# Expert stage: GpSimd splits the next weights ahead of its scatter-adds, VectorE empties PSUM ahead of the last aiming

### What is the reference?

```python
B, T, C = (4, 512, 256); E, K = (8, 2); EH, SH = (512, 1024)   # here x is (4, 256, 256): N = 1024, cap = 320
kept_w, kept_pair = jax.lax.top_k(wmat, cap)
kept_tok = pair_tok[kept_pair]
xe = xf[kept_tok]
h = jax.nn.gelu(jnp.einsum('ecd,ehd->ech', xe, fc1_w) + fc1_b[:, None, :], approximate=False)
oe = jnp.einsum('ech,edh->ecd', h, fc2_w) + fc2_b[:, None, :]
contrib = oe * kept_w[..., None]
y = jnp.zeros((N, Cx), x.dtype).at[kept_tok.reshape(-1)].add(contrib.reshape(-1, Cx))
sh = jax.nn.gelu(xf @ sh1_w.T + sh1_b, approximate=False) @ sh2_w.T + sh2_b
return ((sh + y) * FC_MULT).reshape(Bx, Tx, Cx)
```

### What does the change do?

On GpSimd, the split of the second weights of expert e+2 is issued ahead of the three scatter-adds of expert e, and no longer behind them; this holds for experts 0 to 5, the last two have no such split. On VectorE, in the step of expert 6 alone, the aiming of expert 7 comes behind the second and third tile of expert 6 instead of ahead of them. In the other steps the order on VectorE stays.

```diff
@@ gpsimd @@
                 def one(i, par, left):
-                    scatter(i, par)
                     if left > 1:
                         low_of_w2(i, par + 2)
+                    scatter(i, par)
@@ vector @@
                     if left == 1:
                         low_of_h(i, par + 1)
-                        aim(i, par + 1)
                     rows_out(i, par, range(1, RT))
                     if left > 1:
                         low_of_h(i, par + 1)
+                    if left > 0:
                         aim(i, par + 1)
```

### What does the profiler show before the change?

One profiled execution on the slowest core, in us unless ns is written; L12 is line 12 of the kernel. 1 busy time (PEld: TensorE's weight loads), 2 busy tenths in 40 slices (PEclk: granted clock), 3 DMA queues, 4 the chain that ended last, 5 costly groups with the idle time before them and its releaser, 6 DMA issues. The chain is left out here.

```text
span 644.0 us, 11036 instructions
## 1 busy us (share of the span) xinstructions
PE 601.5 (93%) x3866; PEld 500.0 (78%) x3866; DVE 369.5 (57%) x1117; ACT 380.5 (59%) x756; POOL 311.7 (48%) x216
## 2 busy tenths in 40 slices
PE   7999999999999999989999999999645999999984
PEld 6889999998999899866666666678523798898974
DVE  3455554563565457317676776763448687276871
ACT  4667666664777464328888888863334507366640
POOL 4878657966696564100000110100673474258994
PEclk9999999999999999999999999999858999999996
DMA  7947774676542500010111111602031032358623
GB/s 259 396 160 195 202 183 145 169 186 174 166 152 91 164 0 18 17 55 25 39 58 59 58 58 51 226 2 92 41 119 78 0 108 91 128 140 210 172 34 41
DMA packets 35316, 73.45 MB, mean 114 GB/s; under 512 B 4128, under 2 KB 13728, under 8 KB 34752
## 3 DMA queue, kind: packets, MB, share of 16 engines
q1 hardware_dynamic: 31552, 68.03, 34.1%
q0 software_dynamic: 3712, 4.75, 4.3%
HBM read 58.73 MB, written 14.03 MB: 113 GB/s over the span
## 5 line engine op out<-in xcount | busy, mean ns | idle before, releaser
L632 POOL TENSOR_TENSOR front_cNl<-front_rawN,front_cNh 128x1024 fp32r<-128x1024 f32 x32 | 76.5, 2394 | 33.3 <-ACT front_cNh L477 33.3
L624 POOL TENSOR_TENSOR front_cTl<-front_rawT,front_cTh 128x1024 fp32r<-128x1024 f32 x31 | 73.9, 2390 | 32.0 <-ACT front_cTh L468 32.0
L1078 ACT ACTIVATE all_lent<-all_lent,heads_negmax 128x256 f32<-128x256 f32 x128 | 63.5, 498 | 24.5 <-DVE heads_negmax L1213 24.5
L81 PE MATMUL front_pO<-front_cNh,front_pth 128*128 128x256 f32 x256 | 77.4, 302 | 0.0
L493 ACT ACTIVATE front_pth<-front_ring 128x512 fp32r<-128x512 f32 x64 | 38.1, 596 | 63.5 <-PE front_ring L285 63.1
L1213 DVE CUSTOM_DVE_ANT_0 all_lent<-heads_pS,heads_bias 128x256 f32<-128x256 f32 x128 | 46.6, 420 | 49.7 <-PE heads_pS L984 49.7
L83 PE MATMUL front_pO<-front_cNh,front_ptl 128*128 128x256 f32 x256 | 72.4, 283 | 0.0
L82 PE MATMUL front_pO<-front_cNl,front_pth 128*128 128x256 f32 x256 | 72.3, 282 | 0.0
L729 DVE TENSOR_TENSOR front_ptl<-front_ring,front_pth 128x512 fp32r<-128x512 f32 x64 | 43.9, 686 | 38.1 <-ACT front_pth L493 38.1
L1469 POOL DMA_INDIRECT out<-ffn_junk,exp_index x24 | 44.5, 1855 | 29.6 <-DVE ffn_junk L1845 24.3
L81 PE MATMUL front_pS<-front_cTh,front_qh 128*128 128x512 f32 x126 | 50.6, 402 | 1.5 <-DVE front_cTl L829 1.5
(11 more groups left out here) (274 smaller groups left out, 1706.4 us busy)
## 6 DMA issues: line engine op xcount, KB each, us to landing
front_rawT<-ctxT SPq DMA_DIRECT2D x32, 512.0 KB, 6.0
front_rawN<-ctxN SPq DMA_DIRECT2D x32, 512.0 KB, 4.3
bias_table<-front_table SPq DMA_DIRECT2D x8, 512.0 KB, 6.8
all_room<-fc SPq DMA_DIRECT2D x8, 512.0 KB, 4.0
all_small<-fc SPq DMA_DIRECT2D x8, 512.0 KB, 3.8
heads_bias<-bias_table SPq DMA_DIRECT2D x8, 384.0 KB, 3.4
places<-heads_zeros SPq DMA_DIRECT2D x8, 325.0 KB, 6.0
all_room<-places SPq DMA_DIRECT2D x8, 260.0 KB, 3.3
```

Of the source, the lines that this page charges most:

```text
L81: pe.matmul(out, lhs[0], rhs[0], start=start, stop=False)
L624: pool.tensor_tensor(lo, rawT[:, h % RING, :, :], hi.bitcast(F32), ALU.subtract).then_inc(s["cTl_ok"] if st else first_l[half], 1)
L632: pool.tensor_tensor(lo, rawN[:, h % RING, :, :], hi.bitcast(F32), ALU.subtract).then_inc(s["cNl_ok"], 1)
L1078: act.activation(prob[u % 2][:, a, :], prob[u % 2][:, a, :], ACT.Exp, bias=negmax[:, u % 2, a:a + 1], scale=-1.0, accum_out=sums[:, u % 2, ...
```

### What were the times without the change?

| | before |
|---|---|
| time, median of three | 642.2 us |
| profiled execution: its time, its span | 645.76 us, 644.0 us |
| busy: PE, DVE, ACT, POOL | 601.5, 369.5, 380.5, 311.7 us |
| granted TensorE clock, 565 to 619 us | 1.00 |
| granted TensorE clock, 628 to 644 us | 0.61 |
| PE busy, 565 to 574, 610 to 619, 628 to 644 us | 9.00, 9.00, 6.95 us |
| the 24 scatter-adds, issue to landing, min / median / max | 3.1 / 4.3 / 7.0 us |
| VectorE begins to aim expert 6, expert 7 at | 619.50, 626.45 us |
| layer 2 of expert 6, first matmul; of expert 7 | 621.02, 628.68 us |
| idle of VectorE before the low part of x, at 604.71 and 613.93 us | 1.98, 1.95 us |

### Faster or slower?

Slower: a run takes 0.89% more time than it did.

The kernel is slower: 648.45 us median (646.11 to 650.02, 7 executions) against 642.71 us (641.34 to 645.21, 7 executions); the ratio is 1.0089, 95% interval 1.0065 to 1.0114, or +5.7 us by the medians.

The account below looks back on a forecast made before the run. TensorE was taken to set the pace until about 619 us, then GpSimd's chained scatter-adds. A tail 2 to 3.3 us later plus 0.5 to 1.5 us lost to held aiming, summed as +3 to +4.5, gave 646.0 us, range 643.0 to 649.5.

Parts of the forecast that it names:

- forecast sign: Whole kernel: slower by over 0.5%, chance 0.58; within 0.5% 0.36; faster by over 0.5% 0.06.
- Expert 5's scatter-adds start near 5.5 us later: GpSimd, expert 5: with the 2.92 us split ahead, its scatter-adds begin near 621.7 instead of 616.19 us.
- The move on VectorE saves about 2 us at expert 6: Expert 6's three scatter-adds, begun over 5.9 us, could follow about every 1.9 us, saving some 2 us if ready on time.
- the 2.02 us ahead of it: VectorE, expert 6: time ahead of the aiming, said to hold the second tile and to be removed by the move.
- Tail +2 to +3.3 us: End of the kernel: expert 6's last scatter-add begins at 633.3 to 634.5 instead of 631.20 us, shifting all behind it.
- Later landings hold the aiming of expert e+2: Every round: expert 4's rows land near 621 to 622 us, where aiming began at 619.50; 0.5 to 1.5 us lost.
- VectorE's 1.95 us of idle: VectorE's idle time, said to take most of the delay from later landings in the rounds.
- The way to no change, 643.7 us: Strongest opposing case: slack takes all delay, expert 5's scatter-adds run at 1.6 us each; only about 1.5 us added.

### Why was the prediction right, and where its sizes were off?

The prediction was 646.0 us, +3.8 us, in a range of 643.0 to 649.5 us, with "slower" the likeliest outcome at 0.58. The time is 648.45 us, +5.7 us: inside the range, on the slow side, with the forecast sign. The trace accounts for +4.6 us in the expert stage (82.28 us before, 86.90 us after, counted from ScalarE's first copy of hidden rows). Two parts of it are told apart below: the rounds, from ScalarE's copy of expert 2's second weights to that of expert 7's, where TensorE sets the pace, and the tail, from there to the end. The interval of the ratio, 1.0065 to 1.0114, means +4.2 to +7.3 us, so 4.6 us agrees with it; whether the rest up to 5.7 us is the spread of the stages ahead stays open.

**The main cause.** The change puts GpSimd's split (the low part of expert e+2's second weights) ahead of the scatter-adds of expert e (the three DMAs that add its rows to the output). So these scatter-adds wait for the copy that ScalarE makes once layer 2 of expert e is wholly over, and then for the split of 3.06 us. Expert 5's first scatter-add moved from 1.43 us ahead of the start of that copy to 4.37 us behind it, 5.8 us later. From there to the end the scatter-adds of experts 5, 6 and 7 form one chain, each expert's first held for the landing of the last one's, about 3.8 us from issue to issue, and besides expert 6's part, 2.1 us shorter, nothing in that chain gives back more than 0.2 us. With the new order at expert 5 alone and the move on VectorE, the tail was 29.63 us and the kernel slower by a ratio of 1.0036; with the move on VectorE and the old order throughout the tail was 25.12 us, and in the kernel before, with neither, 26.38 us. So the order at one expert costs 4.5 us of tail by these traces, and 3.1 us are left in the whole change.

Point by point:

- *Expert 5's scatter-adds start near 5.5 us later.* Right: 5.8 us.
- *The move on VectorE saves about 2 us at expert 6, as it removes VectorE's preparation of expert 7 (the aiming) and the 2.02 us ahead of it.* The size came out in the whole change: from the first to the last of expert 6's scatter-adds 5.86 us became 3.73 us. The step is wrong as to what the move removes. With the move alone (old order on GpSimd) it was 4.89 us, so 1.0 us saved, and the tail was 1.3 us shorter. The 2.02 us are almost wholly (1.91 us) what VectorE's split of the hidden rows took longer beside GpSimd's split: 3.38 us before, 3.38 us with the move alone, 1.47 us only where GpSimd's split no longer lay beside it. With the new order on GpSimd and without the move it was 4.26 us, as expert 6's scatter-adds then start so late that they wait little for rows, and the move was worth 0.6 us of tail (30.09 us without it, 29.52 us with it).
- *Tail +2 to +3.3 us.* Right, at the upper end: +3.1 us. It holds part by part: 5.8 us late at the start, 5.0 us for expert 5's scatter-adds where 3.8 to 5.0 us were reckoned, 3.8 us to the next expert's where 4.0 us were; only the reason for expert 6's part is another, as just said.
- *Later landings hold the aiming of expert e+2; VectorE's 1.95 us of idle takes most of it, 0.5 to 1.5 us lost.* The place was right, TensorE stalled for 0.46, 0.89 and 0.25 us ahead of the third tile (64 rows) of an expert's second product, and the rounds grew by 1.5 us, the top of the estimate; in two more traces with the same order in the rounds they were 47.00 and 47.03 us, 0.9 us above the 46.10 us before, so the size is known to some 0.6 us only. The step was mis-sized because it reckoned with landings near expert 4's, and had only one cause. The waits ahead of the aimings of experts 2, 3 and 4 were 3.33, 3.55 and 2.90 us, above the idle time that was to take them; those of 5 and 6 were 1.11 and 0.99 us.
- *What was left out: the split also blocks VectorE.* In the old order the split met VectorE at its split of the first weights, which lasted 1.44 to 1.93 us there and 1.2 us elsewhere, and TensorE did not stall for it in the rounds; the new one puts it on the aiming. With the aiming freed of the wait for landings by two more buffers, the rounds were still 47.05 us, and an operation on three elements lasted 3.54 us to the very end of the split. Only with the split cut to a quarter as well was TensorE busy throughout (45.30 of 45.30 us) and the kernel, which leaves out three quarters of that split for experts 2 to 7 and so has less work, at a ratio of 1.0002 to the one before. I read this as two holds on the same operations, of which the later one counts. How the 1.5 us divide between them with two buffers isn't settled: a short split with two buffers wasn't tried.
- *The way to no change, 643.7 us, if the slack takes all and expert 5's scatter-adds run at 1.6 us each.* Neither happened: the slack was too small in three rounds, and expert 5's second scatter-add lasted 2.84 us. The way was also priced too low: one that lasts 1.57 us is followed by the next after 1.87 us, which makes the tail 2 us longer and not 1.5 us.

The sum was low because both terms came out at or near the top of their estimates: 3.1 + 1.5 = 4.6 us, where the middles of the estimates made 2.65 + 1.0 = 3.65 us. The two estimates add up to 2.5 to 4.8 us; the prediction wrote 3 to 4.5 us. The two parts overlap, too: with the new order for experts 0 to 4 alone the stage grew by 2.3 us, 0.9 us in the rounds and 1.4 us in the tail (2.7 us against the tail of 25.12 us that the same move on VectorE has with the old order), as late scatter-adds delay the next expert's.

### What carries over to other kernels?

Before moving an operation ahead of another on an in-order engine, look up what the moved one waits for: here the split could not begin until the same expert's last product was done, and took the ready scatter-adds with it. At the end of this kernel the chain of transfers that wait for each other's landing passed a start 5.8 us late on to the end, less what its own links gained (2.7 us), while in the middle starts about as late cost 0.9 to 1.5 us over five experts; so an order that costs little in the rounds has to be priced again for the last ones. And where an operation of one engine holds up those of another, as GpSimd's split does VectorE's here, a reordering also changes which ones it meets.

### What was not expected of the hardware?

**GpSimd's split and VectorE's operations with two SBUF inputs exclude each other, even for three elements a partition.** Small operations of the aiming that take 0.22 us or less otherwise lasted 3.54 and 3.55 us in the kernel with four buffers for the aiming and, after the change, 2.34 us, beside a split of 570.62 to 573.54 us. VectorE's operation is shown first, GpSimd's in the second fence:

```profile
571.22 2.34 DVE L1813 SCALAR_TENSOR_TENSOR exp_first<-exp_pay,ffn_iota_f 128x3 f32<-128x3 f32 x1
573.48 0.21 DVE L1815 SCALAR_TENSOR_TENSOR exp_second<-exp_pay,ffn_iota_f 128x3 f32<-128x3 f32 x1
```

```profile
570.62 2.92 POOL L1459 TENSOR_TENSOR at_oTl<-all_small,at_oTl 128x1024 fp32r<-128x1024 f32 x1 [21.09 <-ACT at_oTl L1643]
```

In the kernel before it was VectorE's split of expert 7's hidden rows: 3.38 us in place of 1.47 us, while GpSimd's split ran from 622.25 to 625.17 us.

```profile
623.14 3.38 DVE L1837 TENSOR_TENSOR at_oTh<-all_room,at_oTh 128x1280 fp32r<-128x1280 f32 x1
```

It goes the other way too. Nineteen of GpSimd's full splits in these traces started while VectorE's split of hidden rows was running. Each lasted what was left of that, 0.66 to 0.81 us, and 2.24 to 2.28 us more (after the change, the one at 570.62 us: 0.67 + 2.25 = 2.92 us); the splits cut to a quarter lasted what was left and 0.60 to 0.61 us more.

The Trainium skill, page "SBUF — State Buffer", section "Who interferes with whom", says that a VectorE instruction with two inputs in SBUF contends with a GpSimd instruction that reads SBUF. Its section "Summary: rules for kernel authors" says that of the two the one issued second is blocked until the first ends. The traces agree as to the contention and its end: the blocked operations read two SBUF operands, the small ones end 0.01 to 0.03 us behind the split, and that of 3.38 us ends 1.35 us behind it, about its own length; an operation with one input in PSUM lasted its usual 0.82 us in the midst of a split (at 576.85 us, before). As to the order they agree only in part: the two of 3.54 and 3.55 us are recorded as started 0.64 us ahead of the split and were held all the same, and what held them until the split started stays open.

**A scatter-add waits for a VectorE split that is already running.** After the change, the 128-row scatter-adds usually lasted 1.56 to 1.61 us; that of 623.22 us lasted 2.84 us, and VectorE's split of hidden rows (1.47 us) began at 623.14 us. Before, first and second scatter-adds of 2.0 to 2.4 us were the rule. All eight traces together have 192 scatter-adds, and 45 of them started with 0.2 us or more left of a VectorE split with two SBUF inputs. Each of these was longer than usual (1.56 us, and 1.44 us for 64 rows) by what was left of that split, less 0.07 to 0.14 us. Of the other 147, 143 were within 0.1 us of their usual length, also where a VectorE split started at the same time or later: with the new order for experts 0 to 4 only, the scatter-add of 620.15 us lasted 1.56 us beside a VectorE split of 620.15 to 621.67 us. In three of the remaining four the split started 0.17 or 0.18 us behind the scatter-add, and that one lasted 2.81 us all the same. No run isolates this; it is the agreement of these traces.
